# Routed experts written out pair by pair, with sorted rows that carry their token number and the sum, and a scatter straight to the output

**Profiler page.** How to read it: one execution, slowest core, us unless ns; L and a number is a source line. 1 busy time by engine, 2 the same in 40 slices (tenths; PEclk the granted TensorE clock), 3 DMA queues, 4 the chain that set the end, 5 groups by cost and what they waited for, 6 DMA issues and landing times. The chain is left out here.

```text
span 2165.1 us, 37832 instructions
## 1 busy us (share of the span) xinstructions
PE 1653.8 (76%) x10928; PEld 1062.0 (49%) x10929; DVE 1066.5 (49%) x3463; ACT 865.3 (40%) x1269; POOL 307.2 (14%) x534
## 2 busy tenths in 40 slices
PE   1339999989999991589999999954499992386660
PEld 1114444444444440467777777744378882343430
DVE  5337666667667662334444444445356664621221
ACT  2225555555555551234444444423344441131110
POOL 1021111112111110010000000013200001050005
PEclk9569999999999996579999999976699996597995
DMA  2324334323433403001101110100011116011112
GB/s 75 72 53 63 50 55 61 54 44 61 59 50 55 63 11 93 1 35 49 44 34 48 44 44 34 48 11 0 6 52 41 43 39 233 0 39 34 44 39 78
DMA packets 89518, 105.87 MB, mean 49 GB/s; under 512 B 12116, under 2 KB 71670, under 8 KB 87286
## 3 DMA queue, kind: packets, MB, share of 16 engines
q1 hardware_dynamic: 76278, 87.99, 18.9%
q10 hardware_dynamic: 11008, 11.54, 1.6%
q0 software_dynamic: 2048, 4.20, 0.6%
HBM read 70.15 MB, written 33.55 MB: 48 GB/s over the span
## 5 line engine op out<-in xcount | busy, mean ns | idle before, releaser
L938 DVE CUSTOM_DVE_ANT_0 masked<-ps_s,mask_bf 128x512 bf16<-128x512 f32 x512 | 344.7, 689 | 147.7 <-PE ps_s L615 125.7
L1450 DVE SCALAR_TENSOR_TENSOR x_sb<-e_ps_y,weight,x_sb 128x128 f32 x512 | 144.2, 344 | 281.9 <-PE e_ps_y L1268 281.9
L1268 PEld LDWEIGHTS e_ps_y<-w,e_hid 128*128 128x128 f32 x2048 | 248.2, 192 | 57.4 <-issue 34.4
L615 PE MATMUL ps_s<-k_st,q_st 128*128 128x512 bf16 x512 | 196.9, 385 | 87.9 <-issue 44.9
L1268 PE MATMUL e_ps_y<-w,e_hid 128*128 128x128 f32 x2048 | 249.3, 275 | 0.0
L1368 ACT ACTIVATE e_hid<-e_ps_h,b 128x512 f32<-128x512 f32 x256 | 173.9, 687 | 165.1 <-PE e_ps_h L1255 159.7
L1255 PE MATMUL e_ps_h<-xlnT,w 128*128 x448 | 210.8, 593 | 0.0
L639 PE MATMUL ps_p<-q_st,k_st 128*128 128x256 bf16 x1048 | 201.1, 274 | 0.0
L827 ACT ACTIVATE probsT<-ps_p 128x1024 f32<-128x1024 f32 x130 | 133.2, 1024 | 96.8 <-PE ps_p L639 96.0
L827 ACT ACTIVATE xln<-ps_p 128x1024 f32<-128x1024 f32 x132 | 135.2, 1025 | 81.8 <-PE ps_p L639 81.0
L639 PEld LDWEIGHTS ps_p<-q_st,k_st 128*128 128x128 bf16 x1048 | 103.0, 98 | 85.2 <-issue 1.3
(11 more groups left out here) (327 smaller groups left out, 2651.5 us busy)
## 6 DMA issues: line engine op xcount, KB each, us to landing
k_st<-k_parts SPq DMA_DIRECT2D x128, 128.0 KB
k_parts<-key_parts SPq DMA_DIRECT2D x16, 384.0 KB, 2.7
q_st<-q_parts SPq DMA_DIRECT2D x32, 192.0 KB
ctx_sb<-in_ctx SPq DMA_DIRECT2D x17, 256.0 KB, 19.4
e_rows<-in_ctx SPq DMA_DIRECT2D x16, 256.0 KB, 2.8
sorted_x<-e_zeros SPq DMA_DIRECT2D x8, 512.0 KB
sorted_y<-e_zeros SPq DMA_DIRECT2D x8, 512.0 KB
v_scratch<-e_v_out ACTq DMA_DIRECT2D x16, 256.0 KB, 2.0
```

The source lines that it names most:

```text
L615: pe.matmul(ps_s[j % 2][:], q_st[:, half, h, t * P:(t + 1) * P], k_st[:, half, h, :], start=True, stop=True).then_inc(sem["s_ps"], 1)
L938: dve.tensor_tensor_reduce(masked[:, j % 2, :], ps_s[j % 2][:], mask_bf[:, j // 4, wi, :], 1.0, NO_MAX, ALU.add, ALU.max, m_win[:, c:c + 1 ...
L1268: mm = pe.matmul(ps_y[e % 2][:, t, :], hid[:, e % 2, half, t * P:(t + 1) * P], w2[:, e, half, :], start=(half == 0), stop=(half == 1))
L1450: dve.scalar_tensor_tensor(x_t, ps_y[e % 2][:, t, :], w_t, x_t, ALU.mult, ALU.add).then_inc(y_added, 1)
```

**Timings so far.**

- median of three runs: 2166.72 us
- the profiled execution: 2166.84 us
- its span in the profile: 2165.1 us
- busy over the span: PE, DVE, ACT, POOL: 1653.8, 1066.5, 865.3, 307.2 us

**Computes.**

```python
# h = layernorm(x), [4096, 128]; 32 experts, one is chosen per token
logits = h @ gate_w
score, choice = sigmoid(max(logits)), argmax(logits)
routed = swiglu(h * score, routed_gate_w[choice], routed_up_w[choice], routed_down_w[choice])
shared = swiglu(h, shared_gate_w, shared_up_w, shared_down_w)
out = x + shared + routed          # swiglu(a, g, u, d) = (silu(a @ g) * (a @ u)) @ d, inner width 256
```

**Modification.** A row of the sorted table grows from 128 to 264 columns: the normed and scored token, the sum of residual and shared expert, and the token's number. Each chunk of four rows is therefore scattered once its shared sum is there. Unused rows hold a number past the last token. The routed stage is written out instead of looped: the first 16 pairs without branches, the others in groups of four under a branch, with a branch for each step inside. Six row buffers take the place of two, the up-projection runs two pairs ahead, and the numbers of a pair's two experts are packed into one and fetched between the two matmuls of the pair before. The sum is added as the result leaves PSUM, and GpSimd scatters the rows to the output by token number, dropping numbers out of bounds. `l1_gather` and `sorted_y` are gone.

```diff
+WIDE = 2 * E + 8
+NO_TOKEN = NT * P
...
-                    sp.dma_start(tables[half][bass.ds(row, 8 * P), :].rearrange("(p t) e -> p t e", p=P),
-                                 zeros[:]).then_inc(cleared, 16)
-            sp.wait_ge(cleared, 16 * CHUNKS * len(tables))
+                    row = sp.snap((c * 2 + half) * (4 * P))
+                    sp.dma_start(table[bass.ds(row, 4 * P), :].rearrange("(p t) e -> p t e", p=P),
+                                 empty[:]).then_inc(cleared, 16)
...
+            pool.memset(empty[:], 0.0).then_inc(c_sem["consts"], 1)
             pool.wait_ge(c_sem["consts"], ONE + 2)
+            pool.memset(empty[:, :, 2 * E:2 * E + 1].bitcast(I32), NO_TOKEN).then_inc(c_sem["consts"], 1)
...
-            pool.wait_ge(consts, 4)
+            pool.iota(token[:].rearrange("p t o -> p (t o)"), [[P, NT]], base=0, channel_multiplier=1).then_inc(consts, 1)
...
-            s.mark(dve.tensor_tensor(xln[:], xln[:], score[:].unsqueeze(2).broadcast_to([P, NT, E]), ALU.mult))
+            s.mark(dve.tensor_tensor(sent[:, :, 0:E], sent[:, :, 0:E], score[:].unsqueeze(2).broadcast_to([P, NT, E]),
+                                     ALU.mult))
+            s.mark(dve.tensor_copy(sent[:, :, 2 * E:].bitcast(I32), token[:].broadcast_to([P, NT, WIDE - 2 * E])))
...
+            by_pair = tile_expert[:].rearrange("o (i t) -> o i t", t=2)
+            s.mark(dve.scalar_tensor_tensor(expert_pairs[:].unsqueeze(2), by_pair[:, :, 1:2], float(E1),
+                                            by_pair[:, :, 0:1], ALU.mult, ALU.add))
...
             for t in range(NT):
+                if t % CT == 0:
+                    pool.wait_ge(y_added, ONE + t // CT + 1)
                 pool.indirect_dma_start(sorted_x, bass.IndirectOffsetOnAxis(ap=position[:, t:t + 1], axis=0),
-                                        xln[:, t, :], None).then_inc(sent, 16)
-            pool.wait_ge(sent, 16 * NT)
+                                        sent[:, t, :], None).then_inc(scattered, 16)
...
-                dve.tensor_tensor(x_c, x_c, ps_y[0][:], ALU.add).then_inc(y_added, 1)
+                dve.tensor_tensor(sent[:, bass.ds(c * CT, CT), E:2 * E], x_c, ps_y[0][:],
+                                  ALU.add).then_inc(y_added, 1)
...
+def l1_routed(nc, ident, spare, sorted_x, out, wgu, wd, expert_pairs, n_tiles):
+
...
+    DEPTH = 6
+    SURE = NT // 2
...
-        rows = a.sb("x_rows", [P, 2, 2, E])
+        rows = spare[:, 0:DEPTH * 2 * WIDE].rearrange("p (d t c) -> p d t c", d=DEPTH, t=2)
...
+        loaded = [a.sem(f"x_loaded{n}") for n in range(DEPTH)]
+        stored = [a.sem(f"x_stored{half}") for half in range(2)]
         sem = {n: a.sem("x_" + n) for n in (
-            "loaded0 loaded1 rowsT_ps rowsT_sb gu_ps act_ready hid_ready hidT_ps hidT_sb y_ps y_sb stored0 stored1").split()}
-        a.start_at_one()
+            "rowsT_ps rowsT_sb gu_ps act_ready hid_ready hidT_ps hidT_sb y_ps y_sb").split()}
         block = st.enter_context(nc.Block())
-
-        def first(i):
-            return isinstance(i, int) and i == 0
+        out_rows = out.rearrange("b s e -> (b s) e")
 
         def pipeline(eng, *stages):
 
+
             count = eng.value_load(n_tiles[0:1, 0:1], min_val=NT, max_val=TILES)
-            for lead, step in sorted(stages, key=lambda stage: -stage[0]):
-                for i in range(lead):
-                    step(i, i % 2)
-            with eng.Fori(0, TP // 2 - 2) as j:
-                for half in range(2):
-                    for lead, step in stages:
-                        i = j * 2 + half + lead
+
+            def turn(k):
+                for lead, step in stages:
+                    i = k + lead
+                    if 0 <= i < SURE:
+                        step(i)
+                    elif SURE <= i < TP:
                         with eng.If(count > i * 2):
-                            step(i, (half + lead) % 2)
-            for last in range(TP - 4, TP):
-                for lead, step in stages:
-                    if last + lead < TP:
-                        with eng.If(count > (last + lead) * 2):
-                            step(last + lead, (last + lead) % 2)
+                            step(i)
+            for k in range(-max(lead for lead, step in stages), SURE):
+                turn(k)
+            for k in range(SURE, TP, 4):
+                with eng.If(count > k * 2):
+                    for more in range(4):
+                        turn(k + more)
+
+        def await_stored(eng, i):
+            eng.wait_ge(stored[i % 2], 32 * (i // 2 + 1))
 
         @block.sync
         def _(sp):
-            def load(i, half):
-                row = i * 2 * P if isinstance(i, int) else sp.snap(i * 2 * P)
-
-                if not first(i):
-                    sp.wait_ge(sem["rowsT_ps"], ONE + i - 1)
-                sp.dma_start(rows[:, half, :, :], sorted_x[bass.ds(row, 2 * P), :].rearrange(
-                    "(t p) e -> p t e", p=P)).then_inc(sem[f"loaded{half}"], 16)
-
-            def store(i, half):
-                row, y_at = i * 2 * P, ONE + i + 1
-                if not isinstance(i, int):
-                    row, y_at = sp.snap(row), sp.snap(y_at)
-                sp.wait_ge(sem["y_sb"], y_at)
-                sp.dma_start(sorted_y[bass.ds(row, 2 * P), :].rearrange("(t p) e -> p t e", p=P),
-                             y[:, half, :, :]).then_inc(sem[f"stored{half}"], 16)
-            pipeline(sp, (3, load), (0, store))
+            def load(i):
+                if i >= DEPTH:
+                    await_stored(sp, i - DEPTH)
+                sp.dma_start(rows[:, i % DEPTH, :, :], sorted_x[i * 2 * P:(i + 1) * 2 * P, :].rearrange(
+                    "(t p) e -> p t e", p=P)).then_inc(loaded[i % DEPTH], 16)
+            pipeline(sp, (0, load))
 
         @block.tensor
         def _(pe):
-            experts = [[pe.alloc_register(f"x_expert{half}{t}") for t in range(2)] for half in range(2)]
-
+            experts = [[pe.alloc_register(f"x_expert{n}{t}") for t in range(2)] for n in range(4)]
             for registers in experts:
                 for register in registers:
                     pe.reg_mov(register, 0)
 
-            def turn(i, half):
-                pe.wait_ge(sem[f"loaded{half}"], ONE + (i - half) * 8 + 16)
-                if not first(i):
-                    pe.wait_ge(sem["rowsT_sb"], ONE + i)
+            def fetch_experts(i):
+                pair = pe.value_load(expert_pairs[0:1, i:i + 1], min_val=0, max_val=E1 * E1 - 1)
+                pe.reg_mov(experts[i % 4][0], pair % E1)
+                pe.reg_mov(experts[i % 4][1], pair // E1)
+
+            def expert(i, t):
+                return nc.s_assert_within(pe.snap(experts[i % 4][t]), 0, E1 - 1, skip_runtime_bounds_check_because=(
+                    "the loaded pair is bounded"))
+
+            def turn(i):
+                pe.wait_ge(loaded[i % DEPTH], 16 * (i // DEPTH + 1))
+                pe.wait_ge(sem["rowsT_sb"], i)
                 for t in range(2):
-                    mm = pe.transpose(ps_t[:, t, :], rows[:, half, t, :], ident[:])
+                    mm = pe.transpose(ps_t[:, t, :], rows[:, i % DEPTH, t, 0:E], ident[:])
                 mm.then_inc(sem["rowsT_ps"], 1)
 
-            def expert(half, t):
-                return nc.s_assert_within(pe.snap(experts[half][t]), 0, E1 - 1, skip_runtime_bounds_check_because=(
-                    "loaded with these bounds"))
-
-            def up(i, half):
+            def up(i):
+                e = [expert(i, t) for t in range(2)]
+                pe.wait_ge(sem["rowsT_sb"], i + 1)
+                if i >= 2:
+                    pe.wait_ge(sem["hid_ready"], i - 1)
                 for t in range(2):
-                    pe.reg_mov(experts[half][t], pe.value_load(expert_of[0:1, bass.ds(i * 2 + t, 1)], min_val=0,
-                                                               max_val=E1 - 1))
-                e = [expert(half, t) for t in range(2)]
-                pe.wait_ge(sem["rowsT_sb"], ONE + i + 1)
-
-                if not first(i):
-                    pe.wait_ge(sem["hid_ready"], ONE + i - 1)
-                for t in range(2):
-                    mm = pe.matmul(ps_gu[half][:, t, :], rowsT[:, half, t, :],
+                    mm = pe.matmul(ps_gu[i % 2][:, t, :], rowsT[:, i % 2, t, :],
                                    wgu[:, bass.ds(e[t], 1), :].rearrange("p o c -> p (o c)"), start=True, stop=True)
+                    if t == 0 and i + 1 < TP:
+                        fetch_experts(i + 1)
                 mm.then_inc(sem["gu_ps"], 1)
 
-            def turn_hidden(i, half):
-                pe.wait_ge(sem["hid_ready"], ONE + i + 1)
-                pe.wait_ge(sem["hidT_sb"], ONE + i)
+            def turn_hidden(i):
+                pe.wait_ge(sem["hid_ready"], i + 1)
+                pe.wait_ge(sem["hidT_sb"], i)
                 for t in range(2):
                     for k in range(2):
```

(172 more changed lines are left out.)

7 lines of the change are left out of this document (3 added, 4 removed).

**Estimate beforehand.** The kernel was taken to be bound by a chain of short stages in the last 215 us. 2166.7 - 46 (routed experts) - 49 (tail) + 6 (given back) = 2078 us, range 2062 to 2098.

**Outcome.** The kernel now needs 4.6% less time.

The changed kernel takes 2068.36 us (median of four runs, 2065.97 to 2069.03) against 2167.22 us for the kernel before on the same chip: a ratio of 0.9543, 95% interval 0.9527 to 0.956, so about 99 us less. The prediction was 2078 us with a range of 2062 to 2098.

A forecast was written before the change was run, and what follows sets the result against it.

The forecast's parts named there:

- The wait that the prediction named: Routed stage: 36.5 us of "issue" ahead of the up-projections, from fetching two expert numbers and taking branches, would mostly go.
- The size of a pair: Routed stage: about 6.1 us per pair of tiles would become 4.0, for a stage of 106 us, 46 less.
- The 10 us put down for filling: Routed stage: time to fill the pipeline, counted beside the pairs in the 106 us.
- a denser engine keeps its clock: TensorE in the routed stage: reason for estimating 4.0 us per pair against 4.24 busy at a mean clock of 0.90.
- The tail: After the last result: 57.2 us of barrier, gathers, additions and stores become two scatters, landing and close, 8 us, 49 less.
- What is given back ahead of the routed stage: Before the routed stage: the last four scatters of sorted rows wait for the last shared-expert sum, 6 us net lost.
- the 7 us put down for them: Before the routed stage: four scatters of sorted rows at 1.27 us each and a landing add 7 us.
- the microsecond expected back from the barrier: Set against the time given back: one barrier fewer returns about 1 us.
- The danger that was named: Routed stage: each pair waits for its two scatters; over 8.2 us per pair eats the gain, 9 gives 2187; slower 0.02.

**Why the prediction was right.**

**The main cause.** The kernel got faster by about 99 us because of two things. The routed stage fell from 152.4 to 93.2 us, as TensorE no longer runs out of queued matmuls while its sequencer, which reads its instructions, fetches expert numbers into registers: with both fetches of a pair left in front of its up-projection, starting the up-projection two pairs ahead instead of one took that stage from 140.3 to 100.0 us. And the gather at the end, in which TensorE had nothing to do, gave way to scatters beside the matmuls: the time from the last result to the end fell from 57.2 to 10.7 us, and with a gather put back alone it was 49.9 us.

**The wait that the prediction named was the right one, and its reason was half right.** It read 36.5 us of "issue" ahead of the up-projections as the sequencer's fetches and branches. They were that, the fetches above all: in the pair of the old kernel in which the up-projection starts 2.05 us behind the transposes of the product (2008.82 to 2010.87), the trace puts 0.23 us on a branch and an index, 1.60 us on the two fetches and the rest on waits that were met. But they showed only because TensorE stood waiting for the product of the pair at hand when the sequencer came to them. One pair ahead, one packed fetch in front of the up-projection made a pair 0.72 us longer than a fetch behind a matmul (4.53 against 3.81 us); two pairs ahead the same move cost nothing (3.27 us either way). So the two remedies cover the same time and don't add up:

| routed stage, us, one profiled execution each | up one pair ahead | up two pairs ahead |
|---|---|---|
| two fetches in front | 140.3 | 100.0 |
| one packed fetch in front | 119.4 | 94.6 |
| one packed fetch behind a matmul | 103.5 | 93.2 |

In all six the pairs are written out, and the first 16 pass no branches. Either remedy alone gives 37 to 40 us, both give 47. The Trainium skill has a rule that fits in "Perfetto Trace Analysis", section "Sequencer Loop": the sequencer pushes engine instructions into a queue and executes control instructions itself; the runs agree, since the same fetch costs 0.72 us or nothing, by what was queued.

The branches, the other half of the reason, were worth little here. With one pair of look-ahead, steps with four or five branches took 0.11 to 0.12 us longer than steps without (3.92 against 3.81 us, 4.65 against 4.53), and in the changed kernel both took 3.27.

**The size of a pair was off: 4.0 us was forecast, 3.27 us measured.** That is the mis-sized term: it took 17.5 us too much for 24 pairs. The 10 us put down for filling were too few in turn, as the stage holds 14.7 us beside its 24 times 3.27; its first two steps took 4.81 us each at a granted clock of 0.50. Together the stage took 93.2 us instead of 106. The estimate of a pair leaned on 4.24 us of busy time, which held stretches at the lower clock.
```profile
2000.57 1.72 PE x_ps_gu L2397 x4
2002.29 0.22 PE x_ps_t L2388 x2
2002.51 0.89 PE x_ps_y L2417 x8
2003.40 0.44 PE x_ps_h L2408 x4
```

1.72 + 0.22 + 0.89 + 0.44 = 3.27 us: the stage is bound by TensorE's own work. That a denser engine keeps its clock was forecast, and it did here. The busy times by engine of the kernel before, over most of its routed stage:

```profile
core 0: us, PE busy (x) PEld busy (x) DVE busy (x) ACT busy (x) POOL busy (x), PEclk, DMA share, GB/s
1975.00:2108.00 133.00, 90.79 (x402) 56.20 (x402) 31.59 (x66) 26.27 (x44) 0.00 (x0) 0.94 0.15 42
```

The granted clock was 0.94 there, with 90.79 of 133 us busy, and 1.00 after the change, with 75.77 of 81 us busy. The Trainium skill says in "TensorE: Matmul & The Clock Gate", section "What's actually happening", that the engine is throttled by default and activity releases it; the two rows agree, as far as two rows can.

**The tail was forecast 49 us shorter and became 46.5 us shorter.** Its cause was right, in part under a wrong name: of the old 57.2 us, 9.8 lay between the last result and the first gather. With the gather put back behind the written-out pairs that was 4.4 us, so some 5 us belonged to the loop that runs on over unused pairs, and not to the gather: in the old trace TensorE's sequencer still takes branches at 2115.93, 8.1 us after the last result, and is the last to reach the barrier. At the new end 10.7 us remain instead of 8: the last scatter is issued 2.4 us after the last result, since GpSimd is still at the scatters before it, and 7.3 us pass from its end to the end of the span, where some 5 were forecast.

**What is given back ahead of the routed stage was forecast as 6 us and is 7.8.** The last four scatters of sorted rows now wait for the last sum of the shared expert, as forecast, and the 7 us put down for them were right: 5.0 us from the last sum to the end of the last scatter and a landing of 2.4. But the microsecond expected back from the barrier that fell away does not show. That barrier stood between the routed stage and the gather, so it lies in the old 57.2 us and was counted in the tail already.

**The total came closer than its terms.** The routed stage gave 13 us more than forecast, the tail 2.5 us less, and 1.8 us more were given back; these errors partly cancel, and about 9 us remain; the median, 2068.36 us, lies 9.6 us under the forecast.

**The danger that was named, pairs waiting for their scatters, is real and small.** Toward the end one scatter landed late, and a load of rows had to wait for it. Two lines of the chain of the changed kernel:

```profile
2038.93 4.35 DMA out_x<-x_y,xln
2043.30 2.89 DMA xln<-sorted_x
```

TensorE stood 1.27 us for those rows, and that step from pair to pair took 5.01 us. With plain stores in place of the scatters, and the gather back at the end, the routed stage was 2.7 us shorter, no more.

**What stays open.** Written-out pairs with the two old fetches in front, one pair ahead, still have a routed stage 12.1 us shorter than the old loop (140.3 against 152.4 us; median step 5.34 against 5.94). Part of it can be told from the traces. The first 16 written-out pairs lack the loop's four or five branches, worth some 2 us at 0.11 us a pair. And in nearly every second pair of the old loop the second fetch's register load took 0.54 to 0.58 us instead of 0.30, some 3 us over 11 of them; why is open. For the other 7 us the loop's registers and its waits on computed values are a likely reason, but row buffers, loads and stores differ as well, and no run took them apart.

**What to carry to other kernels.**

Where an engine's idle time reads "issue", ask what the engine has queued when the sequencer reaches the fetches and branches: a wait for another engine's result drains the queue, and the control work behind it is then paid nearly in full. One more step of look-ahead, or control work moved behind a long matmul, each hides most of it, so price them together and don't add their gains. And when a stage's cost is estimated from busy time, take it from a stretch at the clock that the changed stage will have, and count from the start of one group to the start of the next where they follow without a gap.

**What the runs showed of the hardware.**

A fetch of a number from SBUF into a register of TensorE's sequencer costs about 0.7 us where it shows. With one pair of look-ahead the up-projection started 0.49 us behind the start of the transposes without a fetch in front, 1.14 us with one, and 1.95 us with two; the steps were 3.81, 4.53 and about 5.27 us. Only part of that is the load: in the run with two fetches the record of a load lasts 0.30 us, and the next load starts 0.82 us after it, with register work and a check of bounds between them. The Trainium skill gives about 600 ns as the floor of a `tensor_load` in "DMA: Bandwidth & Descriptors", section "Latency and other measured facts"; the loads here, of one number, were shorter, at 0.30 us in most cases and up to 0.58 in the old loop. Branches were cheaper: with one pair of look-ahead, steps with four or five of them took 0.11 to 0.12 us longer than those without, and in the changed kernel both took 3.27 us. With two fetches and two pairs of look-ahead they did show, at 3.51 to 3.68 against 3.36 us in most steps. And an indirect transfer held GpSimd for 0.97 to 0.98 us whether it scattered rows of 1,056 bytes or of 512, so carrying the sum and the token number along cost the scatter nothing there.
